# A fused filter-and-gate network, 16 images on one core: layer 3's preparation earlier, its second 1x1 convolution as three fp32r matmuls

## The chip, the cores and the metric

One core of one Trainium2 chip. The metric is the device time of one launch in microseconds (us). The times shown are medians of three runs.

## What is computed

`x` is 16 images x 64 channels x 128 x 128, fp32. Layer 0 upsamples, filters, applies a leaky ReLU, filters and downsamples. Layer 1 is a gated block, and the change lies in its second half:

```python
y = ln2d(x, ln1_w, ln1_b); y = pw(y, pw1_w, pw1_b); y = dwconv3(y, dw_w, dw_b)
y = simple_gate(y)                                  # x1 * x2 over the channel halves
w = sigmoid(pw(y.mean(axis=(2, 3)), sca_w, sca_b)); y = pw(y * w, pw2_w, pw2_b)
x = x + beta1 * y                                   # "x2" in the kernel
y2 = pw(ln2d(x, ln2_w, ln2_b), pw3_w, pw3_b)        # layer 3
y2 = pw(simple_gate(y2), pw4_w, pw4_b)              # pointwise 4
return x + beta2 * y2
```

## The kernel before

The first 1580 us or so are layer 0, which the change leaves alone. Then 17 batches follow (`batch(b, conv, tail, nxt)` on every engine). Batch b convolves image b (pointwise 1 folded into nine 3x3 taps) and beside it does the tail of image b-1: attention, pointwise 2, layer norm 2, layer 3 and pointwise 4. A batch has 28 slots (`SLOTS`). In slot i TensorE convolves one block of four rows: in even slots first 18 half-array matmuls for two blocks with the low weights (L945), then in every slot a small edge correction (L951) and nine full matmuls with the high weights (L959). After that comes the tail's share:

- slots 1 to 8: pointwise 2, two blocks a slot (L978). Its weights `wbd2_b` are the weights scaled by the attention, made on ScalarE in slot 0 (L1282, L1285, semaphore `w2_ready`), which reads the attention sum from bank 4.
- slots 9 to 12: layer norm 2. `norm_coefs` on VectorE (L1601 to L1611), with a square root on ScalarE (L1243) for which a table is loaded and then replaced again by the sigmoid's (L1245); then layer 3's weights scaled by the coefficients (L1725) and split into high and low fp32r parts (L1728, L1730), and its bias (L1037, L1734).
- slots 12 to 29 (slots 28 and 29 are the next batch's 0 and 1, the "spill"): layer 3 and pointwise 4, block j in slot 12 + j. x2 is split into a high part (`x2_hi`, ScalarE, L1252) and a low part (`x2_lo`, GpSimd, L727), each one slot ahead and with two buffers. TensorE multiplies (L998, six half-array fp32r matmuls into banks 5 and 6), ScalarE adds the bias (L1265), VectorE gates (`gate_ffn`, L1650), and only then may TensorE write banks 5 and 6 for the next block. Two slots after layer 3 comes pointwise 4: one fp32 matmul (L987, two records of the trace each), and VectorE adds the result to x2 (`add_ffn`, L1662).

Beside it ScalarE normalises the next 16 rows (L1098, once in four slots), splits them into high parts (L1109) and drains each convolved block (L1201); GpSimd makes their low parts (`split_lo`, L718, four pieces in four slots), for which the convolution's low-weight matmuls of every fourth slot wait (`split_done`); VectorE gates each block (L1621). The last 16 rows of an image take a side way: TensorE (L1013), ScalarE (L1218, L1228), then 16 VectorE steps on 128x1024 (`side_tap`, L1674), placed by the table `TAPS_AT`. Every engine takes its work in program order.

## Time and profile before

| | us |
|---|---|
| median of 3 runs | 4095.32 (4092.82 to 4096.06) |
| the profiled execution | 4096.84 |
| its span | 4095.0 |
| TensorE busy | 3906.3 (95%) |
| VectorE busy | 2702.8 (66%) |
| ScalarE busy | 2642.1 (65%) |
| GpSimd busy | 1336.1 (33%) |
| mean granted TensorE clock | 0.975 |

The profile describes one execution. Its span runs from the first to the last instruction. "Busy" is the time in which an engine has an instruction under way; how much of it is on the path is read from the chain of waits, not from the share.

### The profile page before, as it was taken

To read this page: it belongs to the slowest core of one execution; us is meant where nothing else is said; L and a number is where in the kernel's file an instruction comes from. 1 tells how busy PE (TensorE), PEld (TensorE's weight loads), DVE (VectorE), ACT (ScalarE), POOL (GpSimd) and SP (SyncE) were. 2 spreads that over 40 slices of the span, in tenths; PEclk is the share of its full clock that TensorE was granted. 3 is DMA by queue.
4 is the path that set the end of the run, shared out by engine and by line. 5 is a ranking of instruction groups with operands and counts; after the bars stand their busy time and mean duration, and the time that the engine had idled before them with its cause. 6 is when DMAs were issued, how large, how long until landed. Compare 5 with 4: busy or idle time off the path is not lost.

```text
span 4095.0 us, 124074 instructions
## 1 busy us (share of the span) xinstructions
PE 3906.3 (95%) x48276; PEld 3044.2 (74%) x48276; DVE 2702.8 (66%) x4559; ACT 2642.1 (65%) x3897; POOL 1336.1 (33%) x1037
## 2 busy tenths in 40 slices
PE   7999999999999998999999999999999999999996
PEld 7999999999999997666666666666666666666662
DVE  7566666666666665676676676676676676676676
ACT  4777777777777775565665665665665665665663
POOL 3111111111111112443443443443443443443442
PEclk9999999999999999999999999999999999999998
DMA  2354444444444445644544544544544544544532
GB/s 66 87 139 131 131 131 131 132 132 131 132 132 131 132 131 137 151 99 102 137 103 100 137 108 99 135 104 100 134 104 100 137 102 100 140 100 99 140 75 72
DMA packets 366617, 479.09 MB, mean 117 GB/s; under 512 B 30304, under 2 KB 292704, under 8 KB 343904
## 3 DMA queue, kind: packets, MB, share of 16 engines
q1 hardware_dynamic: 363504, 476.47, 46.8%
q8 instruction: 105, 1.72, 0.2%
q14 instruction: 80, 0.66, 0.1%
q10 hardware_dynamic: 2928, 0.24, 0.0%
HBM read 342.39 MB, written 134.22 MB: 116 GB/s over the span
## 4 chain that ended last, share of the span: by engine, by line
PE 86%; DVE 6%; ACT 4%; issue 2%; POOL 1%; DMA 0%; SPq 0%; DVEq 0%; ACTq 0%; POOLq 0%
PE bank L959 20%; PE bank L767 19%; PE bank L759 13%; PE bank L945 11%; PE bank L752 6%; PE bank L998 5%; PE bank L978 5%; PE bank L987 5%; ACT rawc L1098 2%; DVE side_acc L1674 2%; PE bank L1013 1%; DVE gate L1650 1%; DVE gate L1621 1%; PE bank L951 1%; POOL split L718 1%
## 5 line engine op out<-in xcount | busy, mean ns | idle before, releaser
L959 PE MATMUL bank<-split,w_hi 128*128 128x512 f32 x4032 | 1083.8, 414 | 0.0
L718 POOL TENSOR_TENSOR split<-rawc,split 64x640 fp32r<-64x640 f32 (+1 forms) x448 | 696.4, 1554 | 853.0 <-ACT split L1109 829.2
L1427 DVE TENSOR_TENSOR gate<-gate,bank 128x512 f32<-128x512 f32 x1024 | 635.2, 683 | 499.0 <-ACT gate L1133 498.8
L959 PEld LDWEIGHTS bank<-split,w_hi 128*128 128x128 f32 x4032 | 748.4, 195 | 174.0 <-issue 22.1
L767 PE MATMUL bank<-t_out,gate 128*64 128x67 f32 x24576 | 798.4, 223 | 2.2 <-ACT gate L1142 2.2
L767 PEld LDWEIGHTS bank<-t_out,gate 128*64 128x64 f32 x24576 | 762.3, 136 | 35.4 <-issue 1.5
L759 PE MATMUL bank<-t_out,res 64*128 64x134 f32 x8192 | 776.0, 278 | 1.9 <-DVE gate L1427 1.9
L1621 DVE SCALAR_TENSOR_TENSOR gate<-bank,col_o,t_gate 64x512 f32<-64x512 f32 x448 | 332.7, 743 | 659.3 <-ACT t_gate L1201 543.6
L1201 ACT ACTIVATE t_gate<-bank,col_o 64x512 f32<-64x512 f32 x448 | 306.3, 684 | 674.5 <-PE bank L959 670.2
L759 PEld LDWEIGHTS bank<-t_out,res 64*128 64x128 f32 x8192 | 725.6, 188 | 19.8 <-issue 2.1
L671 POOL TENSOR_TENSOR res<-res,rawc 128x512 f32<-128x512 f32 x256 | 268.5, 1049 | 1256.1 <-PE bank L752 1247.8
L752 PE MATMUL bank<-t_out,res 64*128 64x134 f32 x4096 | 578.9, 282 | 1.7 <-POOL res L671 1.7
L1142 ACT ACTIVATE gate<-bank 128x512 f32<-128x512 f32 x512 | 305.7, 597 | 405.8 <-PE bank L767 405.8
L945 PE MATMUL bank<-split,w_lo 64*128 64x512 f32 x4032 | 549.8, 415 | 11.9 <-POOL split L718 11.9
L727 POOL TENSOR_TENSOR part<-res,part 128x512 fp32r<-128x512 f32 x256 | 344.2, 1345 | 632.8 <-ACT part L1252 630.9
L1133 ACT ACTIVATE gate<-bank 128x512 f32<-128x512 f32 x1024 | 531.6, 625 | 0.7 <-PE bank L759 0.6
L945 PEld LDWEIGHTS bank<-split,w_lo 64*128 64x128 f32 x4032 | 410.5, 194 | 143.4 <-issue 62.6
L752 PEld LDWEIGHTS bank<-t_out,res 64*128 64x128 f32 x4096 | 506.6, 188 | 2.0 <-issue 2.0
L1265 ACT ACTIVATE t_gate<-bank,bias 64x512 f32<-64x512 f32 x512 | 349.0, 682 | 192.4 <-PE bank L998 121.0
L1650 DVE SCALAR_TENSOR_TENSOR gate<-bank,bias,t_gate 64x512 f32<-64x512 f32 x512 | 382.8, 748 | 68.3 <-ACT t_gate L1265 64.5
L998 PE MATMUL bank<-part,w_part 64*128 64x512 f32 x1536 | 261.7, 446 | 113.9 <-DVE gate L1650 67.4
L1674 DVE SCALAR_TENSOR_TENSOR side_acc<-side_y,dwc,side_acc 128x1024 f32<-128x1024 f32 x256 | 364.3, 1438 | 2.4 <-DVE ln2ab L1611 2.4
(159 smaller groups left out, 3450.0 us busy)
## 6 DMA issues: line engine op xcount, KB each, us to landing
rawc<-l_out SPq DMA_DIRECT2D x192, 576.0 KB, 7.4
res<-in_x SPq DMA_DIRECT2D x256, 256.0 KB, 3.0
l_out<-res SPq DMA_DIRECT2D x256, 256.0 KB, 2.3
stage<-l_out SPq DMA_DIRECT2D x512, 128.0 KB, 2.8
res<-l_out SPq DMA_DIRECT2D x128, 512.0 KB, 6.9
out_y<-t_out SPq DMA_DIRECT2D x256, 256.0 KB, 3.2
rawc<-l_out SPq DMA_DIRECT2D x32, 544.0 KB, 6.4
side_x<-l_out SPq DMA_DIRECT2D x32, 288.0 KB, 4.8
```

Of the source, the lines that this page charges most:

```text
L718: pool.tensor_tensor(low, rawc[lanes, slot, half * HALF_ROWS + lo:half * HALF_ROWS + hi, :], low, ALU.subtract).then_inc(split_done, 1)
L752: return nc.tensor.matmul(X_BANKS[i][:, m * UP + at:m * UP + at + UP_N], biased[rows, slot, 2 * i + m, :], band[rows, 0, 0:UP_N], start=(m ...
L759: return nc.tensor.matmul(Z_BANKS[2 * i + c][:, m * UP + at:m * UP + at + UP_N], s1[rows, par, 2 * i + m, c * P:(c + 1) * P], band[rows, 1 ...
L767: mm = nc.tensor.matmul(acc[cols:cols + TILE, at:at + DOWN_N], data[:, cols:cols + TILE], band[:, a, UP_N + k * DOWN_N:UP_N + (k + 1) * DO ...
L945: nc.tensor.matmul(CONV_BANKS[(i + half) % 4][:, :], w_lo[lanes, t, :], window(lanes, half, t), start=(t == 0), stop=False, skip_group_che ...
L959: mm = nc.tensor.matmul(acc[:, :], w_hi[:, t, :], window(slice(0, P), i % 2, t), start=False, stop=(t == 8), skip_group_check=True)
L998: mm = nc.tensor.matmul(bank[5 + half][:, :], w3_part[lanes, wt, :], part[lanes, j % 2, dt, :], start=(t == 0), stop=(t == 2))
L1133: nc.scalar.activation(z[:, k, i, c, :, :].rearrange("p m u -> p (m u)"), Z_BANKS[2 * i + c][:, :], ACT.Copy, scale=SLOPE).then_inc(z_scal ...
L1427: nc.vector.tensor_tensor(zc, zc, Z_BANKS[2 * i + c][:, :], ALU.max).then_inc(z_ready, 1)
L1621: nc.vector.scalar_tensor_tensor(out=gate[lanes, at * N:(at + 1) * N], in0=CONV_BANKS[i % 4][0:C, :], scalar=col_o[0:C, 2:3], in1=t_gate[: ...
L1650: ins = nc.vector.scalar_tensor_tensor(out=gate2[lanes, j % 2, :], in0=bank[5 + half][lanes, :], scalar=bias3[lanes, 0:1], in1=t_gate2[lan ...
L1674: nc.vector.scalar_tensor_tensor(out=side_half(h), in0=side_window(t, h), scalar=dwc[:, t:t + 1], in1=side_half(h), op0=ALU.mult, op1=ALU. ...
```

## The change

Four things. Layer 3's preparation is moved: the weights one slot earlier, the bias matmul in front of slot 12's convolution and the bias at the head of slot 12 on VectorE, the x2 parts two slots ahead instead of one with three buffers, a square-root table load put in front (`sqrt_warm`). Pointwise 4 becomes three fp32r matmuls on a high part (`gate2_hi`, ScalarE) and a low part (`gate2_lo`, GpSimd), with its weights split once at the start. It runs three slots behind layer 3 instead of two, so three blocks instead of two spill into the next batch, and TensorE's wait for `w2_ready` is in slot 0 instead of slot 1. The side work's tables are placed anew. Some preparation buffers share memory with `side_t`, which changes nothing in the path taken here.

```diff
-        SPILL = FFN_AT + TAIL + 2 - SLOTS
+        PARTS_AT = FFN_AT - 2
+        SPILL = FFN_AT + TAIL + 3 - SLOTS
-        SIDE_AT = 2
+        SIDE_AT = 3
-        TAPS_AT = {8: 1, 9: 1, 10: 2, 11: 2, 12: 2, 13: 1, 14: 1, 15: 1, 17: 1, 18: 1, 19: 1, 21: 1, 22: 1}
-        SIDE_T_AT = SLOTS - 1 - BLOCKS
+        TAPS_AT = {9: 2, 10: 1, 11: 1, 13: 1, 14: 1, 15: 1, 16: 1, 17: 1, 18: 1, 19: 1, 20: 1, 21: 2, 22: 2}
+        SIDE_T_AT = SLOTS - 2 - BLOCKS
# GpSimd
+            def gate2_lo(b, j):
+                n = b * TAIL + j
+                pool.wait_ge(g2_hi_ready, n + 1)
+                pool.tensor_tensor(part2[:, j % 2, 1, :], gate2[:, j % 2, :], part2[:, j % 2, 0, :],
+                                   ALU.subtract).then_inc(g2_parts, 1)
...
-                    if tail and 0 <= i - FFN_AT + 1 < TAIL:
-                        x2_lo(b - 1, i - FFN_AT + 1)
+                    if tail and 0 <= i - PARTS_AT < TAIL:
+                        x2_lo(b - 1, i - PARTS_AT)
+                    if tail and 0 <= i - FFN_AT - 2 < TAIL:
+                        gate2_lo(b - 1, i - FFN_AT - 2)
+                    if b > 1 and i < SPILL - 1:
+                        gate2_lo(b - 2, TAIL - SPILL + 1 + i)
# TensorE
-                if j >= 2:
-                    pe.wait_ge(gate2_ready, n - 1)
-                    if j >= 4:
-                        pe.wait_ge(sum_ready, n - 3)
-                    nc.tensor.matmul(bank[3 + j % 2][:, :], wbd4[:, :], gate2[:, j % 2, :], start=True,
-                                     stop=True).then_inc(pw4_done, 1)
+                if j >= 3:
+                    o = j - 3
+                    pe.wait_ge(g2_parts, n - 2)
+                    if o >= 2:
+                        pe.wait_ge(sum_ready, n - 4)
+                    for t, (wt, dt) in enumerate(((1, 0), (0, 0), (0, 1))):
+                        mm = nc.tensor.matmul(bank[3 + o % 2][:, :], wbd4_part[:, wt, :], part2[:, o % 2, dt, :],
+                                              start=(t == 0), stop=(t == 2))
+                    mm.then_inc(pw4_done, 1)
...
-                    if tail and i == PW2_AT:
+                    if tail and i == (0 if b > 1 else PW2_AT):
                         pe.wait_ge(w2_ready, b)
# ScalarE
+            def gate2_hi(b, j):
+                n = b * TAIL + j
+                act.wait_ge(gate2_ready, n + 1)
+                if not (isinstance(b, int) and b == 0 and j < 2):
+                    act.wait_ge(pw4_done, n - 1)
+                nc.scalar.activation(part2[:, j % 2, 0, :], gate2[:, j % 2, :], ACT.Copy).then_inc(g2_hi_ready, 1)
...
+                    if tail and i == LN2_AT:
+                        nc.scalar.activation(sqrt_warm[:, :], swap[:, 0:1], ACT.Sqrt)
# VectorE
-                    dve.wait_ge(pw4_done, n - 1)
+                    dve.wait_ge(g2_parts, n - 1)
...
-                    if tail and i == LN2_AT + 2:
+                    if tail and i == LN2_AT + 1:
                         nc.vector.tensor_scalar(w3_rows_b[:, :], w3_rows[:, :], ln2ab[:, 0:1], None,
```

The order of the instructions, at three places. TensorE, slot 0 of a batch and the head of slot 1, before. `gtot` is the attention sum, L959 the convolution, L987 pointwise 4, L978 pointwise 2:

```order
L1026 MATMUL bank4<-gtot,wsca 128x1 [waits sum_ready,gtot_ready]
L951 MATMUL bank0<-edge_cols,corr_part 128x4x2
L955 MATMUL bank0<-edge_top,corr_part 128x128
L959 MATMUL bank0<-split,w_hi 128x512 x9
L987 MATMUL bank3<-gate2,wbd4 128x512 [waits sum_ready,gate2_ready]
L951 MATMUL bank1<-edge_cols,corr_part 128x4x2
L959 MATMUL bank1<-split,w_hi 128x512 x9
L987 MATMUL bank4<-gate2,wbd4 128x512 [waits sum_ready,gate2_ready,w2_ready]
```

The same place in the changed kernel, where the lines are some 20 to 23 further down:

```order
L1049 MATMUL bank4<-gtot,wsca 128x1 [waits sum_ready,gtot_ready]
L971 MATMUL bank0<-edge_cols,corr_part 128x4x2
L975 MATMUL bank0<-edge_top,corr_part 128x128
L979 MATMUL bank0<-split,w_hi 128x512 x9
L1009 MATMUL bank4<-part2,wbd4_part 128x512 [waits sum_ready,g2_parts,w2_ready]
L1009 MATMUL bank4<-part2,wbd4_part 128x512 x2
L971 MATMUL bank1<-edge_cols,corr_part 128x4x2
L979 MATMUL bank1<-split,w_hi 128x512 x9
```

The wait for `w2_ready` has moved from after slot 1's convolution to after slot 0's, and what waits now writes bank 4.

GpSimd, slots 8 to 12 (four pieces of `split`, then x2's low parts), before:

```order
L718 TENSOR_TENSOR split<-rawc,split 64x5x128 [waits split_hi,split_done]
L718 TENSOR_TENSOR split<-rawc,split 64x5x128 [waits split_done]
L718 TENSOR_TENSOR split<-rawc,split 64x5x128 [waits split_hi,split_done]
L718 TENSOR_TENSOR split<-rawc,split 64x5x128 [waits split_done]
L727 TENSOR_TENSOR part<-res,part 128x512 [waits x2_hi_ready,split_done]
L727 TENSOR_TENSOR part<-res,part 128x512 [waits x2_hi_ready,x2_parts]
```

and in the changed kernel:

```order
L726 TENSOR_TENSOR split<-rawc,split 64x5x128 [waits split_hi,split_done]
L726 TENSOR_TENSOR split<-rawc,split 64x5x128 [waits split_done]
L735 TENSOR_TENSOR part<-res,part 128x512 [waits x2_hi_ready,split_done]
L726 TENSOR_TENSOR split<-rawc,split 64x5x128 [waits split_hi,x2_parts]
L726 TENSOR_TENSOR split<-rawc,split 64x5x128 [waits split_done]
L735 TENSOR_TENSOR part<-res,part 128x512 [waits x2_hi_ready,split_done]
L735 TENSOR_TENSOR part<-res,part 128x512 [waits x2_hi_ready,x2_parts]
```

The first x2 part now stands between the second and the third piece of the rows that slot 12 convolves.

ScalarE, slots 8 to 10, in the changed kernel (before, the two L1228 steps stood in slot 7, the table load behind slot 10's `t_gate`, and the `part` behind the sigmoid's table load, in slot 11):

```order
L1224 ACTIVATE t_gate<-bank0,col_o 64x512 [waits gate_done,conv_done]
L1132 ACTIVATE split<-rawc 128x10x128 [waits chunk_normed,conv_done]
L1251 ACTIVATE side_acc<-side_y,col_o,dwc 128x1024 [waits side_gated,side_y_ready]
L1251 ACTIVATE side_acc<-side_y,col_o,dwc 128x1024
L1224 ACTIVATE t_gate<-bank1,col_o 64x512 [waits gate_done,conv_done]
L1132 ACTIVATE split<-rawc 128x10x128 [waits chunk_normed]
L1324 ACT_TABLE_LOAD
L1324 ACTIVATE sqrt_warm<-swap 128x1
L1275 ACTIVATE part<-res 128x512 [waits x2_ready]
L1224 ACTIVATE t_gate<-bank2,col_o 64x512 [waits gate_done,conv_done]
```

Everything from the side work to the table load now stands in front of the first x2 part.

## Rows read from the trace of the kernel before

**Rows 1.** The longest of TensorE's waits: line, releaser, us in total, times, longest.
```profile
PE bank L998 <- DVE gate L1650: 67.4, 30, 3.6
```

**Rows 2.** Timeline of TensorE, slots 12 to 14: start, us, line, [idle before].
```profile
2682.60 2.39 PE L945 MATMUL bank<-split,w_lo 64*128 64x512 f32 x18
...
2687.17 0.50 PE L1037 MATMUL bank<-ln2ab,wbd 128*128 128x1 f32 x4
2690.46 1.21 PE L998 MATMUL bank<-part,w_part 64*128 64x512 f32 x6 [2.80 <-DVE w_part L1730]
...
2698.66 1.65 PE L998 MATMUL bank<-part,w_part 64*128 64x512 f32 x6 [3.41 <-DVE gate L1650]
...
2706.56 1.02 PE L987 MATMUL bank<-gate,wbd 128*128 128x512 f32 x2
```

**Rows 3.** Busy time and granted clock (PEclk) of one microsecond.
```profile
2691.00:2692.00 1.00, 1.00 (x6) 0.40 (x3) 1.00 (x2) 0.00 (x0) 1.00 (x1) 0.50 0.00 0
```

**Rows 4.** Timeline of TensorE: a wait in the first batch.
```profile
1660.40 2.39 PE L945 MATMUL bank<-split,w_lo 64*128 64x512 f32 x18 [1.84 <-POOL split L718]
```

**Rows 5.** Timeline of TensorE: the attention sum of three tails, the first followed through the text.
```profile
2624.10 0.37 PE L1026 MATMUL bank<-gtot,wsca 128*128 128x1 f32 x2 [0.70 <-DVE gtot L1749]
...
2777.52 0.37 PE L1026 MATMUL bank<-gtot,wsca 128*128 128x1 f32 x2 [0.71 <-DVE gtot L1749]
...
3999.20 0.37 PE L1026 MATMUL bank<-gtot,wsca 128*128 128x1 f32 x2 [0.75 <-DVE gtot L1749]
```

**Rows 6.** Timeline of TensorE: the end of slot 0's convolution.
```profile
2626.57 1.02 PE L987 MATMUL bank<-gate,wbd 128*128 128x512 f32 x2
```

**Rows 7.** Timeline of ScalarE, slot 0.
```profile
2629.07 0.40 ACT L1285 ACTIVATE wbd_b<-wbd,attn 128x128 f32<-128x128 f32 x1
```

**Rows 8.** Timeline of GpSimd, slots 8 to 11.
```profile
2673.88 8.28 POOL L718 TENSOR_TENSOR split<-rawc,split 64x640 fp32r<-64x640 f32 x4 [15.49 <-ACT split L1109]
```

**Rows 9.** Timeline of ScalarE, slots 7 to 10.
```profile
2666.07 2.38 ACT L1228 ACTIVATE side_acc<-side_y,col_o,dwc 128x1024 f32<-128x1024 f32 x2
...
2672.46 1.27 ACT L1109 ACTIVATE split<-rawc 128x1280 fp32r<-128x1280 f32 x1
...
2681.05 1.28 ACT L1243 ACT_TABLE_LOAD   x1
```

**Rows 10.** GpSimd's x2 parts, 14 batches: ns min/median/max.
```profile
L727 POOL TENSOR_TENSOR part<-res,part x238: 1262/1292/1830, 1781.1 to 3991.1; 128x512 fp32r<-128x512 f32 x119
```

**Rows 11.** GpSimd's split pieces, 14 batches: ns min/median/max.
```profile
L718 POOL TENSOR_TENSOR split<-rawc,split x404: 1196/1457/2887, 1774.9 to 3972.8; 64x640 fp32r<-64x640 f32 x130, 64x512 fp32r<-64x512 f32 x5
```

**Rows 12.** Timeline of TensorE, slots 18 to 24.
```profile
2727.19 1.02 PE L987 MATMUL bank<-gate,wbd 128*128 128x512 f32 x2
...
2737.65 1.02 PE L987 MATMUL bank<-gate,wbd 128*128 128x512 f32 x2
2738.60 0.96 PE L998 MATMUL bank<-part,w_part 64*128 64x512 f32 x6
...
2742.67 0.96 PE L998 MATMUL bank<-part,w_part 64*128 64x512 f32 x6
...
2747.94 1.02 PE L987 MATMUL bank<-gate,wbd 128*128 128x512 f32 x2
...
2758.42 1.02 PE L987 MATMUL bank<-gate,wbd 128*128 128x512 f32 x2
```

**Rows 13.** Timeline of VectorE, slots 17 to 20.
```profile
2723.36 1.86 DVE L1674 SCALAR_TENSOR_TENSOR side_acc<-side_y,dwc,side_acc 128x1024 f32<-128x1024 f32 x1
...
2729.56 1.28 DVE L1674 SCALAR_TENSOR_TENSOR side_acc<-side_y,dwc,side_acc 128x1024 f32<-128x1024 f32 x1
2730.75 1.51 DVE L1650 SCALAR_TENSOR_TENSOR gate<-bank,bias,t_gate 64x512 f32<-64x512 f32 x2
...
2736.84 1.51 DVE L1650 SCALAR_TENSOR_TENSOR gate<-bank,bias,t_gate 64x512 f32<-64x512 f32 x2
```

**Rows 14.** Timeline of ScalarE: one high part, slot 19.
```profile
2732.83 0.62 ACT L1252 ACTIVATE part<-res 128x512 fp32r<-128x512 f32 x1
```

More of the change, by code:

```diff
@@ L998, in ffn_block @@
                             mm = nc.tensor.matmul(bank[5 + half][:, :], w3_part[lanes, wt, :],
-                                                  part[lanes, j % 2, dt, :], start=(t == 0), stop=(t == 2))
+                                                  part[lanes, j % PARTS, dt, :], start=(t == 0), stop=(t == 2))
                             if t == 2:
@@ L1024, in between @@
                             if b > 1:
-                                pe.wait_ge(sum_ready, (b - 2) * TAIL + TAIL - 2)
+                                pe.wait_ge(sum_ready, (b - 2) * TAIL + TAIL - 4)
                             nc.tensor.matmul(side_bank[:, 4:5], wsca[:, :], gtot[:, :], start=True,
                                              stop=True).then_inc(sca_done, 1)
+                        if tail and i == FFN_AT:
+                            pe.wait_ge(ln2_ready, b)
+                            for o in range(2):
+                                mm = nc.tensor.matmul(norm_bank[:, 8 + o:9 + o], wbd3[:, o, :], ln2ab[:, 1:2],
+                                                      start=True, stop=True)
+                            mm.then_inc(b3_done, 1)
                     if conv:
@@ L1032, in batch @@
                         between()
-                    if tail and i == LN2_AT + 3:
-                        pe.wait_ge(ln2_ready, b)
-                        for o in range(2):
-                            mm = nc.tensor.matmul(norm_bank[:, 8 + o:9 + o], wbd3[:, o, :], ln2ab[:, 1:2],
-                                                  start=True, stop=True)
-                        mm.then_inc(b3_done, 1)
-                    if tail and i == PW2_AT:
+                    if tail and i == (0 if b > 1 else PW2_AT):
                         pe.wait_ge(w2_ready, b)
@@ L1053, in batch @@
                         side_up(b, i - SIDE_AT)
-                    if tail and FFN_AT <= i < FFN_AT + TAIL + 2:
+                    if tail and FFN_AT <= i < FFN_AT + TAIL + 3:
                         if i == FFN_AT:
@@ L1701, in batch @@
                             zero_row(*following)
+                    if tail and i == FFN_AT:
+                        dve.wait_ge(b3_done, b)
+                        nc.vector.tensor_tensor(bias3[:, :], norm_bank[:, 8:10], col[:, PW3B1:PW3B2 + 1],
+                                                ALU.add).then_inc(w3_ready, 1)
                     if conv and 0 <= i - SIDE_T_AT - 1 < BLOCKS:
```

46 lines of the change are left out of this document (28 added, 18 removed).

## The prediction

> **What bounds the kernel now.** The chain of waits that ended last is TensorE for most of the span, so the question at every place is whether TensorE stands still, and for whom. I read its waits first, then the timeline of all engines over one tail of the long middle part, which 14 batches repeat, then the granted clock. I write Cn for the time at which slot n's convolution ends; it is the start of the pointwise 4 row behind it. The longest waits sit at layer 3's start, for VectorE [rows 1]. In the tail that I follow, slot 12's low matmuls start at 2682.60 and C12 is 2687.17; layer 3's block 0 waits 2.80 us for the weights, block 1 waits 3.41 us for the first gating, and C14 is 2706.56 [rows 2]. So this stretch takes 23.96 us. Behind the first wait the granted clock is 0.50, which is 1.2 GHz [rows 3], and from block 0 to block 1 it takes 8.20 us with 3.41 of waiting, so 4.79 for work that takes 3.13 at full clock (2742.67 less 2738.60 less 0.95 for pointwise 4 [rows 12]): the slow clock cost 1.7 us there. After block 1 it cost another 2.6 (7.90 from block 1 to C14, against 5.27 from 2742.67 to 2747.94 [rows 2, 12]). A tail takes 152.7 us on average (2777.52 to 3999.20, eight tails), the followed one 153.4 (2624.10 to 2777.52) [rows 5], so the mean tail loses some 0.7 less than the one I follow.
>
> **The change, step by step, for one middle tail.**
>
> (1) The weight wait, w2_ready. Slot 0's convolution ends at 2626.57 [rows 6] and the scaled weights are ready at 2629.07 + 0.40 = 2629.47 [rows 7]. ScalarE makes them behind its own drain of slot 0's block, so they follow C0 by 2.9 us whatever comes before. Today a whole convolution block lies between and nothing waits. Now pointwise 4 in slot 0 waits for them, with the convolution of slot 1 behind it on TensorE: +2.9 us. A wait of 2.80 brought the slow clock every time I looked, one of 1.84 did not (its 18 matmuls took 2.39 us, as everywhere [rows 4]), so I add the 1.7 of above, with 0 and 2.6 as the ends. **+4.6** (2.9 to 5.5).
>
> (2) Layer 3's start. The 2.80 us go: the weights are made one slot earlier and the bias matmul no longer stands behind the convolution. What is late next is the split of the rows that slot 12 convolves. Today GpSimd's four pieces run back to back and end at 2673.88 + 8.28 = 2682.16, 0.44 us ahead of the low matmuls [rows 8, 2]. Now the first x2 part stands before the last two pieces, and it waits for ScalarE. There, C8 is near 2671.6: drain and first half split end at 2673.73, the two side steps, which were in slot 7, at 2676.1 (2.38), drain of block 9 2676.8, second half split 2678.1, table load 2679.4 (1.28), its small activation 2679.6, high part 2680.3 (0.62) [rows 9, 14]. GpSimd: x2 part 1.3 [rows 10], two pieces of 1.46 [rows 11]: 2680.3 + 4.3 = 2684.6. The low matmuls start 2.1 us late. Nearly 2 us is between the wait that kept the clock and the one that lost it; I count 1.1 us of slow clock, with 0 and 2.6 as ends.
> Then 4.57 as today plus 0.3 for the bias matmul to C12. Block 1 hangs on C12 through ScalarE (drain 0.9, half split 1.3, first of the two bias halves 0.7) and VectorE's gating 1.5 and 0.15 for the semaphore: 4.55 us. TensorE itself is there after 3.3, so 1.2 to 1.3 us of the 3.41 stay. Then 5.27 to C14. In all 2.1 + 1.1 + 4.9 + 4.55 + 5.27 = 17.9 against 23.96; less the 0.7 of the mean tail: **-5.3** (from -6.4, clock kept, to -3.8).
>
> (3) Pointwise 4 by itself. Today 0.86 us (0.95 where layer 3 follows). Three fp32r matmuls: nine take 2.2 in each slot, 0.245 each, so 0.74. Bounds: a gain of 0.2, or nothing. It is 0.12 where TensorE sets the pace; one block more spills into slots 0 to 2, where it costs its full 0.8, less two times 0.13, **+0.55**, and one is missing in slot 14 (in (4)).
>
> (4) Slots 14 to 27, where the new halves land on the other queues. Both weigh on the ring block j, ScalarE's bias, VectorE's gating, block j + 1. It has little slack today: the tap of slot 18 runs to 2730.8, the gating behind it to 2732.26 (C18 + 5.07) [rows 12, 13], and a tap is in the way of the gating wherever it stands in an even slot. (a) After a slot with a normalisation (14, 18, 22) ScalarE reaches the next drain 0.63 us later for one more high part [rows 14]; today the gating ends at 2738.35 and block 8 starts at 2738.60 [rows 13, 12]. So +0.5 in 18/19; in 14/15 the missing pointwise 4 pays for it. (b) Slots 16 and 20 get a tap of 1.2 that they don't have today. Today C20 to block 9 is 5.02 [rows 12]; with a tap the ring takes 5.1 to 5.3, and up to 0.58 more where a GpSimd subtraction runs beside it (1.86 against 1.28 [rows 13]); since the gating before it is late as well, +0.3 to +0.9 over both places. (c) Slot 22 has two taps: C22 to block 11 becomes 2.37 + 2.4 + 1.5 + 0.15 = 6.45 (7.0 beside GpSimd), then 5.27 to C24: 11.7, against 10.48 [rows 12]: +1.2 to +1.8. (d) In slots 23 to 27 the cheaper pointwise 4 shows: -0.4. Together **+2.1** (1.4 to 3.5).
>
> GpSimd carries 16 more subtractions of 1.3 (some 21 us) in a tail of which it is busy 64; the added ones lie in its gaps. SyncE's loads wait for pieces and sums that come 2 to 3 us later, with more than 10 us in hand.
>
> Sum: 4.6 - 5.3 + 0.55 + 2.1 = **+2.0 us a tail**, 14 times: +28. The first tail has no spill and so no (1): -3. The last, without a convolution, gains some 2 us at its start and loses them at its end, where a high and a low part (0.63 + 1.3) lie before the last matmuls. Preparation: one copy and one subtraction, under 1 us. So **+26 us** on the profiled execution's 4096.8, which is 1.5 above the median: 4121 us by the median of 4095.3.
>
> **Two rules of the Trainium skill.** Both table loads of today take 1.28 us, and the activation behind the one at 2681.05 was held up only by VectorE [rows 9]. "ScalarE: Activation LUTs", section "What ACT_TABLE_LOAD costs", gives about 2.66 us for a switch with its drain. By that page the x2 part in (2) would be 1.4 us later, and the total 20 us more; the trace has no such gap, and I stay with 1.28.
> A tap takes 1.86 beside a GpSimd subtraction and 1.28 without, while the gating, which reads PSUM, takes 1.51 in every row [rows 13]. "SBUF — State Buffer", section "Who interferes with whom", says that a VectorE instruction with two SBUF inputs and a GpSimd instruction that reads SBUF shut each other out for a whole instruction. That speaks against this change: by the page every tap could wait for a GpSimd step, some 1.3 us each in the three places of (b) and (c), twice what I allow.
>
> **The rivals.**
> *Faster (chance 0.22).* The mechanism is GpSimd's third piece in slot 10. If the high part reaches it 2 us earlier than I read (the side steps or the table load find a gap on ScalarE), no wait stands before slot 12. It decides at 2682.6: any end before that costs nothing. Then (2) is 4.9 + 4.55 + 5.27 = 14.7, 3.2 us less, a tail ends at -1.2, and all at 4095 - 17 - 6 = about 4071. For it: this end was 0.44 ahead today. Against it: ScalarE's queue is in order and full there. The same side holds a smaller (4): if the ring never binds, TensorE's pace gives (4) = -3, 4045 us.
> *Slower by more (0.15).* Taps meet the new subtractions every time and both new waits lose the clock in full: (1) 5.5, (2) -3.8, (4) 3.5 to 4: +6 a tail, about 4180.
> *No difference (0.10).* (1) without the slow clock and (2) with its clock kept give -0.8 a tail, a mix of the two about 0: 4087 to 4103.
> *My forecast (0.53)*, 4103 to 4160.
> That pointwise 4 does not get cheaper at all is worth 0.12 a block, 1.5 us a tail at most, and lies within this.
>
> **How the numbers follow.** A difference under 0.2% (8 us) can't be told from none here. Faster 0.22, same 0.10, slower 0.68 (0.53 + 0.15). The range 4066 to 4163 takes in the split rival and the forecast, and leaves out the far end on either side, under 0.2 together.
>
> **What would show it.** In the profile after: TensorE waits 14 times about 2.8 us for ScalarE's `wbd2_b`, in front of pointwise 4 (right for (1)); its slot 12 low matmuls wait some 2 us for GpSimd's split, and layer 3's block 0 for nothing, block 1 for 1.2 (right for (2)); one pointwise 4 is 0.74 (3); block 11 waits over 1 us for the gating (4). The forecast is wrong if the first is missing, or if a tail takes less than 152.7 us.

## The result, and the profile after

| | before | changed |
|---|---|---|
| median of 4 runs each, us | 4095.7 (4092.8 to 4096.9) | 4195.2 (4191.6 to 4203.9) |
| ratio, 95% interval | | 1.0247 [1.0229, 1.0265] |
| profiled span, us | 4095.0 | 4189.8 |
| mean granted clock | 0.975 | 0.972 |
| TensorE's share of the chain that ended last | 86% | 71% |
| tail, mean of 13 middle ones (attention sum to attention sum), us | 152.97 | 158.73 |
| from the last attention sum to the end, us | 95.8 | 106.7 |

The change makes the kernel 2.5% slower: 100 us, where I had forecast 26. The direction was right, the size wrong, and the time lies outside the range.

TensorE's waits after, from the table of waits (line, releaser, us in total, times, longest):

```profile
PE bank L1021 <- DVE gate L1690: 134.9, 99, 2.6
PE bank L965 <- POOL split L726: 42.9, 32, 6.5
PE bank L1009 <- ACT wbd_b L1320: 40.6, 15, 2.8
```

L1021 is layer 3 (L998 before) and its gating L1690; L965 the low matmuls (L945), L1009 pointwise 4 (L987). The wait for layer 3's weights [rows 1, 2] is gone. The one for the gating has gone from 30 times and 67.4 us [rows 1] to 99 times and 134.9.

One tail of TensorE's timeline, from one attention sum (L1049) to the next, with the rows that wait:

```profile
2658.02 0.38 PE L1049 MATMUL bank<-gtot,wsca 128*128 128x1 f32 x2 [0.69 <-DVE gtot L1789]
...
2663.45 1.42 PE L1009 MATMUL bank<-part,wbd_part 128*128 128x512 f32 x3 [2.79 <-ACT wbd_b L1320]
...
2664.76 3.44 PE L979 MATMUL bank<-split,w_hi 128*128 128x512 f32 x9
...
2723.48 2.41 PE L965 MATMUL bank<-split,w_lo 64*128 64x512 f32 x18 [1.86 <-POOL split L726]
...
2733.20 0.96 PE L1021 MATMUL bank<-part,w_part 64*128 64x512 f32 x6 [1.28 <-DVE gate L1690]
...
2738.55 0.96 PE L1021 MATMUL bank<-part,w_part 64*128 64x512 f32 x6
...
2748.79 0.85 PE L1009 MATMUL bank<-part,wbd_part 128*128 128x512 f32 x3
2749.57 0.97 PE L1021 MATMUL bank<-part,w_part 64*128 64x512 f32 x6
...
2755.19 0.97 PE L1021 MATMUL bank<-part,w_part 64*128 64x512 f32 x6 [1.61 <-DVE gate L1690]
...
2766.93 0.97 PE L1021 MATMUL bank<-part,w_part 64*128 64x512 f32 x6 [1.68 <-DVE gate L1690]
...
2778.62 0.97 PE L1021 MATMUL bank<-part,w_part 64*128 64x512 f32 x6 [1.66 <-DVE gate L1690]
...
2787.12 0.97 PE L1021 MATMUL bank<-part,w_part 64*128 64x512 f32 x6 [2.39 <-DVE gate L1690]
...
2792.50 0.96 PE L1021 MATMUL bank<-part,w_part 64*128 64x512 f32 x6 [1.38 <-POOL part L735]
...
2816.29 0.38 PE L1049 MATMUL bank<-gtot,wsca 128*128 128x1 f32 x2 [0.70 <-DVE gtot L1789]
```

Read it in three stages, against the tail of [rows 2, 5]. C14 is 2738.55 here: slot 14 has no pointwise 4.

| stage | before | after | measured | forecast |
|---|---|---|---|---|
| attention sum to when slot 12's low matmuls could start (2723.48 less 1.86) | 58.50 | 63.60 | +5.1 | +5.15 (1, and 0.55 of 3) |
| from there to C14 | 23.96 | 16.93 | -7.0 | -6.1 |
| C14 to the attention sum | 70.96 | 77.74 | **+6.8** | **+2.1** |

The second line's forecast is 17.9 less 23.96, before the mean tail's 0.7 is taken off. The tail is a fair one: over the 13 middle tails the three lines are +5.15, -6.1 and +6.7 in the mean. Two stages came out near the forecast; the third is three times as long as forecast. Its five long waits are those of blocks 5, 7, 9, 10 and 11, in slots 17, 19, 21, 22 and 23, each one slot behind a slot with a tap (16, 18, 20, 21, 22). Over 12 middle tails, the waits of layer 3 and of the low matmuls from slot 14 on sum to 7.7 us a tail; before there were none. I call them the ring's waits, since they stand in the ring from block to gating to next block.

Why a block is late shows in the rows of GpSimd and of VectorE around slot 16:

```profile
2751.11 1.42 POOL L726 TENSOR_TENSOR split<-rawc,split 64x640 fp32r<-64x640 f32 x1 [0.64 <-ACT split L1132]
```

```profile
2751.15 2.46 DVE L1714 SCALAR_TENSOR_TENSOR side_acc<-side_y,dwc,side_acc 128x1024 f32<-128x1024 f32 x1
2753.54 1.51 DVE L1690 SCALAR_TENSOR_TENSOR gate<-bank,bias,t_gate 64x512 f32<-64x512 f32 x2
```

The tap begins 0.04 us behind a GpSimd subtraction of 1.42 and takes 2.46, which is about the rest of that subtraction and then its own 1.27. The gating stands behind it in VectorE's queue and ends at 2755.05; block 5 starts at 2755.19. TensorE had been free since 2753.58, so of the wait of 1.61 about 1.2 is the collision.

### The profile page after: what moved, and what is told of

Its sections match the earlier page's. It is cut to its first block, busy times and chain, and to the rows that moved or that the text cites. A ratio compares the mean times of both kernels' runs of the same rounds, so it can differ in the third digit from the quotient of the medians.

```text
span 4189.8 us, 125610 instructions
## 1 busy us (share of the span) xinstructions
PE 3890.5 (93%) x48532; PEld 3095.3 (74%) x48532; DVE 2782.0 (66%) x4561; ACT 2781.5 (66%) x4169; POOL 1712.9 (41%) x1293
## 4 chain that ended last, share of the span: by engine, by line
PE 71%; ACT 8%; DVE 8%; issue 7%; POOL 4%; DMA 1%; SPq 0%; ACTq 0%; DVEq 0%; POOLq 0%
PE bank L787 19%; PE bank L979 15%; PE bank L779 12%; PE bank L965 8%; PE bank L772 6%; PE bank L998 4%; POOL split L726 3%; PE bank L1021 3%; PE bank L1009 2%; DVE gate L1690 2%; ACT split L1132 2%; DVE side_acc L1714 2%; ACT t_gate L1296 2%; PE bank L1036 1%; ACT t_gate L1224 1%
## 5 line engine op out<-in xcount | busy, mean ns | idle before, releaser
L979 PE MATMUL bank<-split,w_hi 128*128 128x512 f32 x4032 | 1099.9, 419 | 0.0
L979 PEld LDWEIGHTS bank<-split,w_hi 128*128 128x128 f32 x4032 | 758.5, 197 | 174.5 <-issue 18.5
L965 PE MATMUL bank<-split,w_lo 64*128 64x512 f32 x4032 | 535.0, 405 | 45.4 <-POOL split L726 42.9
L965 PEld LDWEIGHTS bank<-split,w_lo 64*128 64x128 f32 x4032 | 395.5, 187 | 174.5 <-issue 54.7
L735 POOL TENSOR_TENSOR part<-res,part 128x512 fp32r<-128x512 f32 x256 | 375.6, 1467 | 353.6 <-ACT part L1275 351.2
L1690 DVE SCALAR_TENSOR_TENSOR gate<-bank,bias,t_gate 64x512 f32<-64x512 f32 x512 | 382.6, 747 | 71.7 <-ACT t_gate L1296 65.8
L1714 DVE SCALAR_TENSOR_TENSOR side_acc<-side_y,dwc,side_acc 128x1024 f32<-128x1024 f32 x256 | 422.1, 1663 | 0.0
L743 POOL TENSOR_TENSOR part<-gate,part 128x512 fp32r<-128x512 f32 x256 | 353.4, 1380 | 106.5 <-ACT part L1284 91.4
```

The lines of the kernel that those rows point to most:

```text
L735: pool.tensor_tensor(part[:, j % PARTS, 1, :], res[:, j * N:(j + 1) * N], part[:, j % PARTS, 0, :], ALU.subtract).then_inc(x2_parts, 1)
L965: nc.tensor.matmul(CONV_BANKS[(i + half) % 4][:, :], w_lo[lanes, t, :], window(lanes, half, t), start=(t == 0), stop=False, skip_group_che ...
L979: mm = nc.tensor.matmul(acc[:, :], w_hi[:, t, :], window(slice(0, P), i % 2, t), start=False, stop=(t == 8), skip_group_check=True)
L1690: ins = nc.vector.scalar_tensor_tensor(out=gate2[lanes, j % 2, :], in0=bank[5 + half][lanes, :], scalar=bias3[lanes, 0:1], in1=t_gate2[lan ...
L1714: nc.vector.scalar_tensor_tensor(out=side_half(h), in0=side_window(t, h), scalar=dwc[:, t:t + 1], in1=side_half(h), op0=ALU.mult, op1=ALU. ...
```

## The experiments

Fifteen kernels. "Tail" is the mean of 13 middle tails, "ring" the sum of the ring's waits in one of them, "end" the time behind the last attention sum, all in us from the profiled run. The time is the median; the ratio is to the kernel before on the same chip. e1, e4, e9 and e15 leave out the parts that their expectations name.

| run | us | ratio, 95% interval | tail | ring | end |
|---|---|---|---|---|---|
| before | 4095.7 | 1 | 152.97 | 0 | 95.8 |
| changed | 4195.2 | 1.0247 [1.0229, 1.0265] | 158.73 | 7.7 | 106.7 |
| e1, 4 of 16 taps | 4038.9 | 0.986 [0.9844, 0.9876] | 149.19 | 0.8 | 105.0 |
| e2, weights' wait in slot 1 | 4122.5 | 1.0059 [1.0042, 1.0076] | 154.53 | 8.2 | 106.0 |
| e3, split pieces first | 4178.1 | 1.0201 [1.0184, 1.0218] | 157.20 | 7.3 | 108.5 |
| e4, GpSimd only writes | 4092.4 | 0.9989 [0.998, 0.9999] | 153.59 | 3.4 | 101.2 |
| e5, before with layer 3's moves | 4087.8 | 0.9986 [0.9977, 0.9995] | 152.51 | 0 | 92.1 |
| e6, pointwise 4 in fp32 | 4112.6 | 1.0047 [1.0032, 1.0063] | 153.88 | 4.5 | 95.3 |
| e7, side pieces and taps back | 4213.7 | 1.0295 [1.028, 1.0311] | 160.23 | 3.6 | 106.9 |
| e8, three put back | 4141.4 | 1.0116 [1.01, 1.0131] | 155.24 | 3.7 | 105.6 |
| e9, gating's low part only writes | 4164.6 | 1.0174 [1.0159, 1.019] | 157.03 | 6.8 | 101.3 |
| e10, e6 with e2's edit | 4083.5 | 0.997 [0.996, 0.998] | 152.06 | 4.5 | 92.2 |
| e11, e10 with e3's edit, other taps | 4053.8 | 0.9894 [0.9879, 0.9909] | 149.83 | 2.2 | 93.1 |
| e12, e11 with pointwise 4 split | 4110.9 | 1.004 [1.0027, 1.0054] | 152.75 | 5.6 | 106.7 |
| e13, e11, one tap in 16 | 4056.5 | 0.9911 [0.9898, 0.9925] | 150.14 | 3.6 | 93.9 |
| e14, e11, one tap in 20 | 4039.0 | 0.987 [0.9855, 0.9885] | 149.11 | 2.9 | 92.3 |
| e15, one-input taps | 4133.6 | 1.0105 [1.0077, 1.0133] | 155.13 | 6.5 | 108.5 |

**e1: few taps.**

```diff
-SIDE_TAPS = [(t, h) for t in range(1, 9) for h in range(2)]
-TAPS_AT = {9: 2, 10: 1, 11: 1, 13: 1, 14: 1, ... 21: 2, 22: 2}
+SIDE_TAPS = [(t, h) for t in range(1, 3) for h in range(2)]
+TAPS_AT = {9: 2, 10: 1, 11: 1}
```

> The changed kernel with 4 of the 16 side steps (taps), in slots 9 to 11, and none in slots 12 to 27; it leaves out side taps 3 to 8, so the side branch computes less. Theory 1 (the taps, lengthened by GpSimd's subtractions, hold up the gating and so layer 3's next block): TensorE's waits for the gating in slots 18 to 24 (1.61, 1.68, 1.66, 2.39, 1.38 us in the tail from 2716) fall to under 0.5 each, and the slow clock behind the 2.39 goes: 7 to 9 us less a tail, some 100 to 125 us in all, 4070 to 4095 us. Rival A (ScalarE's new high part of the gating, 0.63 us a slot, is what lengthens that chain): the waits stay within 0.4 us of what they are, and the time falls by under 25 us.

156 us less, more than theory 1 asked for. The ring's waits go from 7.7 to 0.8 a tail while ScalarE's high part of the gating stays, so that part alone makes no wait. The taps make the ring late.

**e2 and e3: the two waits that I had priced.**

```diff
-    pe.wait_ge(sum_ready, (b - 2) * TAIL + TAIL - 4)
-nc.tensor.matmul(side_bank[:, 4:5], wsca[:, :], gtot[:, :], start=True,
+    pe.wait_ge(sum_ready, (b - 2) * TAIL + TAIL - 3)
+nc.tensor.matmul(norm_bank[:, 4:5], wsca[:, :], gtot[:, :], start=True,
-if tail and i == (0 if b > 1 else PW2_AT):
+if tail and i == PW2_AT:
     pe.wait_ge(w2_ready, b)
```

> The changed kernel with the wait for ScalarE's scaled pointwise 2 weights back in slot 1 (the attention sum goes to another bank, so that it can stay where it is). My reading of step (1): the 2.79 us wait in slot 0 goes in 14 tails and the slow clock behind it (13 of 14) with it: 3.5 to 4.8 us a tail, 50 to 67 us in all, 4128 to 4145 us. Rival (what the wait covers is late anyway: the spilled pointwise 4 blocks and the side branch wait in its place): under 2 us a tail, 4165 us or more.

e2's time falls by 73 us, 4.2 a tail against my 4.6: right, and nothing stands in the wait's place. The 4.2 are from the profiled run, the slowest of the four (4132.2), and make up 59 us; by the median it would be some 5 a tail.

```diff
-if tail and 0 <= i - PARTS_AT < TAIL:
+if tail and 0 < i - PARTS_AT < TAIL:
     x2_lo(b - 1, i - PARTS_AT)
 ... split_lo pieces of slot i ...
+if tail and i == PARTS_AT:
+    x2_lo(b - 1, 0)
```

> The changed kernel with GpSimd's first x2 low part behind the two last split pieces of slot 10 and not ahead of them. My reading of step (2): TensorE's wait of 1.86 us before slot 12's low matmuls goes, the low part ends some 3 us later but is not needed before slot 14: 1.9 us a tail and the slow clock where it fell, 26 to 35 us in all, 4160 to 4170 us. Rival (the ring of gatings behind it sets the time of the stretch, so that the time is only moved to layer 3's next wait): the waits of blocks 1 to 5 grow by as much, under 10 us in all.

e3 gains 17 us, between the two. The 1.86 us before slot 12 go, but block 1 then waits 1.88 us where it waited 1.28, and the clock behind the wait in slot 0 fell in all 14 tails.

**e4: GpSimd only writes.**

```diff
-pool.tensor_tensor(low, rawc[...], low, ALU.subtract)
+pool.memset(low.bitcast(F32), 0.0)
```

and the same for both other low parts.

> The changed kernel with every subtraction of GpSimd (low parts of the rows, of x2 and of the gating) replaced by an operation that only writes zeros; it leaves out the low parts. VectorE's taps and their places are as they are. Theory 1 (a VectorE operation with two SBUF inputs and a GpSimd operation that reads SBUF shut each other out): every tap takes 1.27 us, none 2.2 to 2.5; TensorE's waits for the gating fall by 0.8 us or more each at blocks 5, 7, 9 and 10, the slow clock behind block 10 goes; 4 to 6 us less a tail from this, and with the 1.86 us before slot 12 gone too some 80 to 110 us in all, 4085 to 4115 us. Rival B (the mere places of the taps, in the way of the gating wherever they are, do it): the taps may read shorter, but the waits at blocks 5, 7 and 9 stay within 0.4 us, and only the 1.86 us go: 26 to 40 us, 4155 to 4170 us.

103 us less, and not one tap is long. VectorE's taps in the view of one tile (ns min/median/max), e4 first, the changed kernel behind it:

```profile
L1711 DVE SCALAR_TENSOR_TENSOR side_acc<-side_y,dwc,side_acc x256: 1206/1274/1282, 1635.8 to 3968.7; 128x1024 f32<-128x1024 f32 x128
```

```profile
L1714 DVE SCALAR_TENSOR_TENSOR side_acc<-side_y,dwc,side_acc x256: 1206/1278/2579, 1635.5 to 4058.4; 128x1024 f32<-128x1024 f32 x128
```

But GpSimd was also busy for 846 us and not 1713, so the run does not say whether the exclusion (a tap that waits out a GpSimd operation) or GpSimd's own lateness counted. 3.4 us of the ring's waits remain, with no long tap among them.

**e5: layer 3's moves on the kernel before.** Its edit is the diff ahead of the prediction without pointwise 4, side pieces, taps and the wait for the weights, and with e3's order.

> The kernel before with layer 3's moves alone (weights and bias earlier, x2 parts two slots ahead in three buffers, the early table load), and the first x2 low part on GpSimd behind the two split pieces of slot 10. Pointwise 4, the wait for pointwise 2's weights, the side pieces and the taps stay as before. By step (2) of the prediction, with the 1.2 us that the order on GpSimd was worth in the last run: 5.3 + 1.2 = 6.5 us less a tail, 14 times, and some 5 in the first and last: 3990 to 4015 us. Rival (the chain of gatings behind takes back what the start gives, since the taps of slots 13 to 22 stand there as before): under 3 us a tail, over 4050 us.

Only 6 us. The rival's figure holds, but not its place: behind slot 14 layer 3 waits for nothing, and this stretch is 71.1 us long in the mean, as before. Block 1 now waits 7 us for the gating.

```profile
2850.30 1.65 PE L1016 MATMUL bank<-part,w_part 64*128 64x512 f32 x6 [7.03 <-DVE gate L1681]
```

The taps of before stand twice in slot 11 and twice in slot 12, and once layer 3's weights no longer come late, these four are what its first gating stands behind. The gain of step (2) hangs on the emptied slot 12.

**e6 and e7: pointwise 4 back, taps back.**

```diff
 # e6: block j does pointwise 4 of j - 2
-pe.wait_ge(g2_parts, n - 2)
-for t, (wt, dt) in enumerate(((1, 0), (0, 0), (0, 1))): ...
+pe.wait_ge(gate2_ready, n - 1)
 ...
+nc.tensor.matmul(bank[3 + j % 2][:, :], wbd4[:, :], gate2[:, j % 2, :], start=True, stop=True)
 # e7
-SIDE_AT = 3
-TAPS_AT = {9: 2, 10: 1, 11: 1, 13: 1, ... 16: 1, ... 20: 1, 21: 2, 22: 2}
+SIDE_AT = 2
+TAPS_AT = {8: 1, 9: 1, 10: 2, 11: 2, 12: 2, 13: 1, 14: 1, 15: 1, 17: 1, 18: 1, 19: 1, 21: 1, 22: 1}
```

> The changed kernel with pointwise 4 back as one fp32 matmul two slots behind, without the high and low parts of the gating; side pieces, taps and the wait for pointwise 2's weights stay as changed. Theory 1 (GpSimd's 16 new subtractions a tail shut VectorE's taps out, and so lengthen the chain from gating to layer 3's next block): the waits at blocks 5, 7 and 9 fall from 1.6 to 1.0 or less and block 10's 2.39 to under 1.8, with the clock kept behind it; 3 to 5 us less a tail, 4120 to 4150 us. Rival (the subtractions that were there before, and the taps' new places, do it): the waits stay within 0.3 us, and only the extra spilled block goes: 4175 us or more.

> The changed kernel with the side pieces and the taps in the slots that they had before (no tap in slots 16 and 20, one in 22). Theory 1 with the new places as a part of it (2 taps stand in the way of blocks 5, 9 and 11 that did not before): the waits of layer 3 behind slots 16, 20 and 22 fall by 0.8 us or more each, the slow clock behind the 2.39 us goes, those behind slots 18 and 14 stay: 2.5 to 4.5 us less a tail, 4130 to 4160 us. Rival (the places don't count, the chain is long for the subtractions alone): under 1 us a tail, 4180 us or more.

e6 is 83 us faster than the changed kernel, more than theory 1 forecast. The waits at blocks 5 and 9 fall to 1.28 and 1.32, block 10's 2.39 to 0.29. By its time e7 misses on both theories: 18 us slower. VectorE has this in slots 11 and 12, and TensorE waits for the gating behind it:

```profile
2731.78 3.88 DVE L1714 SCALAR_TENSOR_TENSOR side_acc<-side_y,dwc,side_acc 128x1024 f32<-128x1024 f32 x2
...
2736.32 3.98 DVE L1714 SCALAR_TENSOR_TENSOR side_acc<-side_y,dwc,side_acc 128x1024 f32<-128x1024 f32 x2
2740.23 1.50 DVE L1690 SCALAR_TENSOR_TENSOR gate<-bank,bias,t_gate 64x512 f32<-64x512 f32 x2
```

```profile
2741.88 1.65 PE L1021 MATMUL bank<-part,w_part 64*128 64x512 f32 x6 [6.22 <-DVE gate L1690]
```

But behind slot 14 it does what theory 1 said of blocks 5 and 9, which wait for nothing, and block 10's 2.39 falls to 0.37. Here is the stretch from C14 to the attention sum in the same tail, 72.42 us long where the changed kernel's took 77.74:

```profile
2749.07 0.96 PE L1021 MATMUL bank<-part,w_part 64*128 64x512 f32 x6
...
2821.49 0.38 PE L1049 MATMUL bank<-gtot,wsca 128*128 128x1 f32 x2 [1.49 <-DVE gtot L1789]
```

In the mean of 13 tails e7 gains 5.3 us there and loses 6.0 at the start of layer 3 and 0.8 ahead of it. With e6 it makes a table of this stretch, in us, by what is done to pointwise 4 and to the side work (its pieces and its taps, which were moved together):

| C14 to the attention sum | pointwise 4 in fp32 | split in three |
|---|---|---|
| side work in its old slots | 71.0 (before), 71.1 (e5) | 72.4 (e7) |
| side work in its new slots | 75.1 (e6) | 77.7 (changed) |

The new slots cost 4.1 us with the fp32 matmul and 5.3 with the split; the split costs 1.4 and 2.6. So most of the loss goes with the new slots. In e4, where the slots are new as well but GpSimd reads nothing, the stretch takes 71.5: the new slots are dear where the taps in them meet GpSimd's subtractions.

**e8: the three edits together.** e2, e3 and e7 in one kernel.

> The changed kernel with all three put back: the wait for pointwise 2's weights in slot 1, the first x2 low part behind the split pieces, side pieces and taps in their old slots; pointwise 4 stays split in three. If the three add up: 73 + 17 + 35 us less than the changed kernel, 4060 to 4080 us, so faster than before by 0.5 to 1%. If the chain of gatings, with GpSimd's 16 further subtractions in it, takes back what the start of layer 3 gives: 4090 us or more.

4141: they don't add up. The start of layer 3 waits for the taps of slots 11 and 12 as in e7 (block 1 some 6.5 us), and that eats what the old slots gain behind slot 14.

**e9: only the new subtractions write.** e4's edit in the low part of the gating alone.

> The changed kernel with one operation changed: GpSimd's low part of the gating writes zeros and reads nothing (it leaves out the gating's low part). ScalarE's high part, the extra block that spills over, the taps and all waits stay. Theory 1 (the 16 new subtractions shut the taps out): block 10's wait of 2.39 falls under 1.8, the slow clock behind it goes, the taps' mean falls from 1.65 to 1.45 or less (1.45 in the run with one fp32 matmul, which has no such subtraction): 50 to 75 us less than the changed kernel, 4120 to 4145 us. Rival A (what the split of pointwise 4 costs comes from ScalarE's high part and the extra spilled block): under 20 us less, 4175 us or more.

31 us less, between the two theories: the 16 new subtractions read by themselves are worth a third of what the split of pointwise 4 costs in e6. Block 10's 2.39 us go, as theory 1 says, but block 11 then waits 1.8, and the old subtractions meet the taps in their new slots as well: their mean is 1.50 us, not 1.45 or less. The other 52 us, e9 against e6, are 3.15 a tail and 6 at the end. 2.2 of the 3.15 are ring waits; of the rest, one part is the clock. The same wait of 2.79 us stands in both, e9 first:

```profile
2811.93 1.45 PE L1008 MATMUL bank<-part,wbd_part 128*128 128x512 f32 x3 [2.79 <-ACT wbd_b L1319]
...
2813.27 3.41 PE L978 MATMUL bank<-split,w_hi 128*128 128x512 f32 x9
```

```profile
2944.83 1.12 PE L1003 MATMUL bank<-gate,wbd 128*128 128x512 f32 x2 [2.79 <-ACT wbd_b L1309]
...
2945.82 2.39 PE L975 MATMUL bank<-split,w_hi 128*128 128x512 f32 x9
```

In e9 the nine matmuls behind it are slow in 14 tails of 14, in e6 in 2. What of the 52 us is ScalarE's high part and what the extra spilled block was not tried apart.

**e10 to e12: towards a better kernel.** e10 is e6 with e2's second edit. e11 adds e3's order and moves the taps of slots 16 and 20 to 10 and 12:

```diff
-TAPS_AT = {9: 2, 10: 1, 11: 1, 13: 1, 14: 1, 15: 1, 16: 1, 17: 1, 18: 1, 19: 1, 20: 1, 21: 2, 22: 2}
+TAPS_AT = {9: 2, 10: 2, 11: 1, 12: 1, 13: 1, 14: 1, 15: 1, 17: 1, 18: 1, 19: 1, 21: 2, 22: 2}
```

> The changed kernel with pointwise 4 back as one fp32 matmul and the wait for pointwise 2's weights back in slot 1; layer 3's moves, the side pieces and the taps' new slots stay. If both edits are worth alone what they were together with the rest (82 and 73 us): 4040 us, at least 4035 to 4060 since only the wait is new ground here: faster than before by 1.0 to 1.4%. If the chain of gatings takes over from the wait in slot 0: 4080 us or more.

> The last kernel with the first x2 low part behind the two split pieces of slot 10, and the taps of slots 16 and 20 moved to slots 10 and 12, where VectorE had 0.9 and 1.3 us to spare. Each of the two taps took 2.45 beside a GpSimd subtraction and cost TensorE a wait of 1.3 us: 2 to 3.5 us less a tail, 10 to 18 us from the order on GpSimd: 30 to 60 us less than the last kernel, about 4000 us. If a tap in slot 12 holds up block 1 as two taps there did (7 us of waiting): slower than the last kernel.

> The same with pointwise 4 split in three matmuls (so the changed kernel with the wait in slot 1, the order on GpSimd and the taps of the last kernel). It tells what the split itself is worth where nothing else stands in its way. Theory 1: GpSimd's 16 subtractions still meet the taps of slots 14, 18, 19, 21 and 22: 30 to 60 us slower than the last kernel. If the gain of 0.12 us a block and less time on TensorE decides: 10 to 25 us faster than the last kernel.

e10 at 4083.5 is slower than the sum of the two edits (4040): the 2.79 us were worth 29 us here, 1.8 a tail, for the clock behind them had been kept in 12 tails of 14 in e6, and in e10 it falls behind the wait of slot 12 in 8 of 14. e11 gains 30 more, the least of what I had allowed; the "about 4000" counted from the 4040 that e10 did not reach. e12 is e11 with the split, and costs 57: theory 1's figure, of which 13.6 lie behind the last attention sum (106.7 against 93.1).

**e13 and e14: one tap in three places.**

```diff
-10: 2, 11: 1, 12: 1, 13: 1, ...
+10: 2, 11: 1, 13: 1, ... 16: 1 ...     # e13
+10: 2, 11: 1, 13: 1, ... 20: 1 ...     # e14
```

> The kernel with layer 3's moves alone, pieces first and re-placed taps (4053.75 us), with the tap of slot 12 moved to slot 16. In slot 12 it cost block 1 a wait of 2.93 us with a slow clock of about 1 us behind it, where 1.27 us of waiting stand without a tap. If only the chain from gating to the next block counts, slot 16 costs at most the 1.3 us that it cost before: 15 to 30 us faster, 4025 to 4040 us. If the tap in slot 16 meets a GpSimd subtraction every time (2.47 us) and brings the wait of 1.3 us at block 5 and one at block 1 stays, under 8 us of difference.

> The same with that tap in slot 20. There the chain is already late (a wait of 0.9 us at block 10 and 1.2 us at block 11): it adds 1.3 us at block 9, so 5 to 20 us faster than with the tap in slot 12, but 5 to 15 us slower than with the tap in slot 16.

Slot 16 gains nothing (4056.5 against 4053.8), slot 20 gains 15 us. The kernel before took 3 us less on this chip than on e11's, so by the ratios slot 16 loses some 6 us and slot 20 gains some 12. In slot 12 the tap costs block 1 a wait of 2.93 instead of 1.87; in slot 16 it costs block 5 one of 1.3, and block 10's 0.9 stays; in slot 20 it costs block 9 1.3, but block 10 then waits 0.3. I had 16 and 20 in the wrong order, since I counted a new wait and not the later one that it takes over. **e14, 4039.0 us, is faster than both kernels**: 1.3% under before.

**e15: the exclusion itself.**

```diff
-nc.vector.scalar_tensor_tensor(out=side_half(h), in0=side_window(t, h), scalar=..., in1=side_half(h), ...)
+nc.vector.tensor_scalar(side_half(h), side_window(t, h), dwc[:, t:t + 1], None, ALU.mult)
```

> The changed kernel with every tap an operation with one SBUF input (window times weight, the sum with what was there before is left out, so it leaves out the side branch's accumulation). GpSimd's operations and their number stay. Theory 1 (the exclusion holds for two SBUF inputs on VectorE): no tap is longer than its shortest by more than 0.2 us, GpSimd's subtractions read shorter too (gating's low parts 1.31 us as with few taps, not 1.38), and TensorE's waits for the gating in slots 18 to 24 fall from 8 us a tail to 3 or less, as in the run in which GpSimd only wrote: 70 us or more less than the changed kernel. Rival (a plain contention for SBUF, or GpSimd's queue that is late by itself): taps still come in short and long rows, and the waits stay over 5 us.

62 us less, but not for theory 1's reason. Its taps, and one beside GpSimd:

```profile
L1714 DVE TENSOR_SCALAR side_acc<-side_y,dwc x256: 675/749/2031, 1638.4 to 4000.6; 128x1024 f32<-128x1024 f32 x128
```

```profile
2750.87 3.73 DVE L1714 TENSOR_SCALAR side_acc<-side_y,dwc 128x1024 f32<-128x1024 f32 x2
2754.51 1.25 DVE L1584 COPY ln1ab<-ln_all 128x2 f32<-128x2 f32 x1
```

```profile
2750.78 1.47 POOL L726 TENSOR_TENSOR split<-rawc,split 64x640 fp32r<-64x640 f32 x1
...
2752.75 1.29 POOL L735 TENSOR_TENSOR part<-res,part 128x512 fp32r<-128x512 f32 x1 [0.50 <-ACT part L1275]
2754.12 1.61 POOL L743 TENSOR_TENSOR part<-gate,part 128x512 fp32r<-128x512 f32 x1
```

With one input a tap takes 0.75 us by itself, not 1.27, and still waits out a whole subtraction. The row of 3.73 holds two taps of 0.75, each behind one of GpSimd's operations. So two SBUF inputs are not what it takes; theory 1 as I put it falls, and the ring's waits stay at 6.5, as the rival said. But the edit changed two things: an operation of the same size that takes 0.75 and not 1.27 also moves its elements faster. So the run does not show what a tap with one input at the old pace would do. Against a plain contention, the other half of the rival, stands that the long taps shown are long by about the rest of GpSimd's operation, and that the gating is never long (last section). Of the 3.6 us a tail that it gains, 1.2 are ring waits; for the rest I can only name the clock, which is kept behind the wait in slot 0 in 9 tails of 14, not in 1. That e4's gain was the exclusion rather than GpSimd's lateness is borne out by the rows of single taps, not by this run.

## Why the prediction was right and wrong

*What bounds it: right.* Both new waits stand where they were put: 2.79 us before pointwise 4 in slot 0, in all 14 tails, and 1.86 us before slot 12's low matmuls. Layer 3's block 0 waits for nothing, block 1 for 1.28.

*(1), +4.6: right.* e2 measures 4.2 (some 5 by the medians). The clock fell behind this wait in 13 of 14 tails:

```profile
2665.00:2666.00 1.00, 1.00 (x3) 0.81 (x4) 0.00 (x0) 0.59 (x1) 0.26 (x1) 0.50 0.00 0
```

This is the microsecond behind the wait above, with a granted clock of 0.50, 1.2 GHz.

*(2), -5.3: right, at the better end (-7.0 and the 0.7 of the mean tail: -6.3; -6.1 in the mean of 13).* The wait was 1.86 and not 2.1, and the clock was kept in all but three tails. The table load behind it took 1.28 us at 2716.97, its small activation started at 2718.26 and the high part at 2718.37, so there is no drain of the size that "ScalarE: Activation LUTs", section "What ACT_TABLE_LOAD costs", of the Trainium skill gives; the trace decides, as in the prediction. What I had not said is that the gain needs slot 12 free of taps (e5, e7).

*(3), +0.55 and 0.12 a block: near.* From a pointwise 4 to the layer 3 row behind it 0.78 us go by (2748.79 to 2749.57), against 0.95 [rows 12]: 0.17 a block. In e2, without the wait in slot 0, the first stage is still 0.6 us longer than before: the block that spills over, at 0.55.

*(4), +2.1 (1.4 to 3.5): the step that failed.* It measured +6.8 in the tail above and +6.7 in the mean of 13. The mechanism was right, the size wrong, and most of all in (b) and (c), the taps' new slots: I priced them at 1.5 to 2.7 together, and by e6 and e7 they cost 4.1 to 5.3. There are three reasons. First, I took a tap beside a subtraction at 0.58 more, from the one such row [rows 13], which overlaps a subtraction only in part. The trace of before had full cases: the longest of its 256 taps took 2.505 us.

```profile
L1674 DVE SCALAR_TENSOR_TENSOR side_acc<-side_y,dwc,side_acc x256: 1259/1276/2505, 1632.6 to 3974.1; 128x1024 f32<-128x1024 f32 x128
```

A tap that starts just behind a subtraction waits 1.2 us. Of the eleven taps from slot 14 on, those of slots 16, 17, 18 and 20 take 2.20 to 2.53, and the pair of slot 21 another 2.0 together:

```profile
2779.96 4.44 DVE L1714 SCALAR_TENSOR_TENSOR side_acc<-side_y,dwc,side_acc 128x1024 f32<-128x1024 f32 x2
2784.32 1.23 DVE L1584 COPY ln1ab<-ln_all 128x2 f32<-128x2 f32 x1
```

The rule that I had cited against the change, "SBUF — State Buffer", section "Who interferes with whom", of the Trainium skill, is borne out by 2.46 against 1.27; I had priced it and then left it out of the range. Second, I charged places by themselves: 0.5 at slot 18, 0.3 to 0.9 at 16 and 20 together, 1.2 to 1.8 at 22. The ring had almost no slack, so a late gating makes the next block late as well, and blocks 5, 7 and 9 wait 1.6 to 1.7 us each. Third, the two taps of slot 21, with the copy behind them, cost more than the two of slot 22 to which I had looked: block 10 waits 2.39 us. The clock fell behind this wait in 13 of 14 tails, and (4) had no term for that, but it cost little: the one tail that kept it is the one above, where block 11 then waits 1.38 for an x2 part, and its third stage is as long as the mean. Only the three tails in which all nine matmuls behind it are slow (4.19 us) are longer, by 1.3 to 1.7.
By the runs: without the taps 0.8 us of the ring's waits are left (e1), without GpSimd's reading 3.4 (e4), without the split of pointwise 4 4.5 (e6), with the side work in its old slots 3.6 (e7), without the new subtractions' reading alone 6.8 (e9). These overlap, and don't add up.

*The ends: wrong.* I let the last tail gain 2 us and lose 2. It lost 10.9. Before, the clock came back there; after, it stays at 0.50 until about 4175, behind nearly all of the tail's blocks. Two blocks of before, then of after, and the granted clock of 50 us after:

```profile
4053.76 0.96 PE L998 MATMUL bank<-part,w_part 64*128 64x512 f32 x6 [1.46 <-DVE gate L1650]
...
4057.23 0.97 PE L998 MATMUL bank<-part,w_part 64*128 64x512 f32 x6 [1.46 <-DVE gate L1650]
```

```profile
4161.85 1.65 PE L1009 MATMUL bank<-part,wbd_part 128*128 128x512 f32 x3 [0.77 <-POOL part L743]
...
4166.00 1.65 PE L1009 MATMUL bank<-part,wbd_part 128*128 128x512 f32 x3 [0.76 <-POOL part L743]
```

```profile
4120.00:4170.00 50.00, 37.92 (x105) 19.88 (x105) 26.22 (x35) 29.86 (x48) 30.42 (x24) 0.50 0.21 53
```

Before, the clock had come back by 4050, and ten blocks took 3.47 us each; after, they take 4.15, which is 7 of the 10.9. The other 3.8 lie behind the last block of layer 3, where I had put 1.9 for the high and the low part. The start gained nothing: layer 3 begins 30.2 us behind the attention sum in both. Every kernel with the split and its subtractions needs 105 us or more in this last tail, the two in which the gating's low part only writes (e4, e9) 101, every one with a single fp32 matmul 92 to 96. Why the clock comes back in some and not in others is open. The first tail, for which I had -3, lost 2.5.

*The sum.* 13 middle tails by 5.76 are 75 us, the last of them 6.2, the first 2.5, the end 10.9: 94.8 between the two spans. The rival "slower by more" named 4180 and the right mechanism for (4), but it needed both waits to lose the clock, and the second kept it; (4) alone went beyond the 4 that it allowed. The faster rival's piece did come earlier than I read, by 0.2 us and not by 2.

## What to carry to other kernels

A ring of waits with no slack does not charge each delay once: sum the work on it over two blocks, with the worst overlap of every operation in the queue ahead of it, and compare with TensorE's own time. Where a rule and a single row differ by a factor of two, ask whether the row is a full case; if not, both ends belong into the range. Look at the longest of an operation's durations over the whole trace, not at one row. A cheap operation moved to another engine is dear if a third engine's operations wait it out, and a gain at one place (layer 3's weights) may need another edit (the taps' slots) to show at all.
